# Two-layer graph network: source blocks padded to one tile, the edge-feature product formed in the sort, a new order in the edge pass

## What was changed

1. A source block is padded to a unit of one tile, not two: 1660 tiles and 415 groups in the layer-0 and send passes. The sums of each tile are then added by themselves (four additions per group, not two), and each tile has its own block number.
2. The sort multiplies the 65 edge features by `w4` and scatters the 128 products with attribute 0 and the five fields: rows of 134 floats for 70. The layer-0 pass adds the products by a matmul with the identity, and no longer turns the features.
3. In the layer-0 pass the copies of the fields move from VectorE to ScalarE, the one-hots are made four groups ahead instead of five, `sum_up` waits for all additions of the group before, and VectorE's order becomes limit(g+2), addition, products(g+2), three additions, one-hots(g+4), dots(g+2), arguments(g+3), sources(g+5).

```diff
-UNIT = (2, 4)
+UNIT = (1, 4)
...
-SRC_1, SRC_HI, DST_LO, DST, DROW = 65, 66, 67, 68, 69
+FIRST_ATTR, SRC_1, SRC_HI, DST_LO, DST, DROW = 128, 129, 130, 131, 132, 133
+SW = 134
...
 # sort, TensorE
+                def turn_attr(at, ahead):
+                    q = at.slot(SLOTS, ahead)
...
+                    wait(pe, attr_t_ready, at.g(ahead))
+                    for j in range(G):
+                        last = t.transpose(ps_attr[0:c.ef, j * P:(j + 1) * P], raw[:, q, j, 0:c.ef], c.ident[:, :])
+                    last.then_inc(attr_turned, 1)
+
+                def product(at):
+                    pe.wait_ge(attr_t_ready, at.g(1))
...
+                    for j in range(G):
+                        last = t.matmul(ps_y[at.slot(2)][:, j, :], attr_t[:, at.slot(2), j * P:(j + 1) * P], c.w4[:, :],
+                                        start=True, stop=True)
+                    last.then_inc(y_ready, 1)
...
+                def body(at):
+                    if at.has(0):
+                        prefix(at)
+                    if at.has(1):
+                        turn_attr(at, 1)
+                    if at.has(0):
+                        product(at)
...
 # sort, ScalarE
+                def evacuate_attr(at, ahead):
...
+                    nc.scalar.activation(attr_t[:, at.slot(2, ahead), :], ps_attr[0:c.ef, :], ACT.Copy).then_inc(attr_t_ready, 1)
...
-                    act.wait_ge(edge_in[q], at.uses(SLOTS) * 16 + (16 if at.last else 0))
+                    wait(act, edge_done[q], at.uses(SLOTS, 0, -1) * (16 * G))
+                    nc.scalar.activation(edge[:, q, :, FIRST_ATTR], raw[:, q, :, 0], ACT.Copy).then_inc(first_ready, 1)
                     nc.scalar.activation(edge[:, q, :, SRC_1:DST],
                                          lo[:, :, at.tiles()].rearrange("p f g -> p g f"), ACT.Copy)
                     nc.scalar.activation(edge_i[:, q, :, DST], ends[:, 1, at.tiles()], ACT.Copy)
+                    act.wait_ge(y_ready, at.g(1))
+                    nc.scalar.activation(edge[:, q, :, 0:P], ps_y[at.slot(2)], ACT.Copy).then_inc(y_out, 1)
...
 # layer 0, GpSimd
                     pool.wait_ge(row_in[q], at.uses(4) * 16)
-                    wait(pool, pre_ready, at.g(1 - 4))
...
 # layer 0, ScalarE: attention(1), evacuate_hot(4), exponential(3), then
-                    if at.has(5):
-                        evacuate_attr(at, 5)
+                    if at.has(4):
+                        fields(at, 4)
...
 # layer 0, VectorE
-                    v.tensor_tensor(dest, dest, ps_sum[at.slot(2)][:, j * ZW:(j + 1) * ZW], ALU.add).then_inc(added, 1)
+                    v.tensor_tensor(dest, dest, ps_sum[j // 2][:, j % 2 * ZW:(j % 2 + 1) * ZW], ALU.add).then_inc(added, 1)
...
-                    v.tensor_copy(c.meta[:, at.tiles(ahead), :], row[:, q, :, SRC_1:DST_LO + 1])
-                    v.tensor_copy(c.where[:, at.tiles(ahead)], row_i[:, q, :, DROW]).then_inc(fields_ready, 1)
...
                     if at.has(2):
                         limit_features(at, 2)
-                    if at.has(3):
-                        arguments(at, 3)
+                    if at.has(0):
+                        add_sums(at, blocks, 0)
                     if at.has(2):
                         products(at, 2)
                     if at.has(0):
-                        add_sums(at, blocks, 0)
+                        for j in range(1, PER):
+                            add_sums(at, blocks, j)
+                    if at.has(4):
+                        hots(at, 4)
                     if at.has(2):
                         dots(at, 2)
-                    if at.has(0):
-                        for j in range(1, PER):
-                            add_sums(at, blocks, j)
+                    if at.has(3):
+                        arguments(at, 3)
                     if at.has(5):
                         sources(at, 5)
-                    if at.has(5):
-                        hots(at, 5)
...
 # layer 0, TensorE
-                        last = t_.matmul(ps_ag[t][:, j, 0:d], attr_t[:, t, j * P:(j + 1) * P], c.w4[:, :],
-                                         start=False, stop=True)
+                        last = t_.matmul(ps_ag[t][:, j, 0:d], c.ident[:, :], row[:, q, j, 0:d], start=False, stop=True)
...
-                    wait(pe, added, at.g(ahead + 1 - 2) * PER + 1 if at.groups is None or at.u + ahead >= 2 else 0)
+                    pe.wait_ge(added, at.g(ahead) * G + 1)
...
-                    if at.has(5):
-                        turn_attr(at, 5)
+                    if at.has(4):
+                        turn_hot(at, 4)
                     if at.has(1):
                         sum_up(at, 1)
                     if at.has(4):
                         look_up(at, 4)
-                    if at.has(5):
-                        turn_hot(at, 5)
```

More of the change, by code:

```diff
@@ L62, in gnn @@
     nb, hid, ef = pl.nb, pl.hid, pl.ef
-    assert d == P and ef == SRC_1 and attr == ef + META
+    assert d == P == FIRST_ATTR
     c = Shared()
@@ L73, in gnn @@
     c.TW = TW = T_META + hid + d
-    c.rows_s = nc.dram_tensor("rows_by_source", [pl.dump[0] + G * P, attr], f32).ap()
+    c.rows_s = nc.dram_tensor("rows_by_source", [pl.dump[0] + G * P, SW], f32).ap()
     c.rows_d = nc.dram_tensor("rows_by_target", [pl.dump[1] + 4 * G * P, TW], f32).ap()
@@ L94, in gnn @@
         c.iota_b = sb("iota_b", [P, P], bf16)
-        c.minus_half = sb("minus_half", [P, P])
+        c.minus_half = sb("minus_half", [P, nb])
         c.part = sb("part", [P, 1])
@@ L123, in gnn @@
         c.b2_col = sb("b2_col", [P, 1])
-        c.blk = sb("blk", [1, 2, pl.map], i32)
+        c.blk = [sb(f"blk{k}", [1, -(-n // P) * P], i32) for k, n in enumerate(pl.units)]
         c.hn = sb("hn", [P, nb, d])
@@ L141, in gnn @@
         c.fill_d = sb("fill_d", [P, G, TW])
-        with nc.sbuf_tensor("fill_s", [P, G, attr], f32) as c.fill_s:
+        with nc.sbuf_tensor("fill_s", [P, G, SW], f32) as c.fill_s:
             setup_phase(nc, c)
@@ L246, in _ @@
                 v.tensor_scalar(c.part1[:, :], c.part_i[:, :], 1, None, ALU.add).then_inc(s_const, 1)
-                v.tensor_scalar(c.minus_half[:, :], c.iota_i[:, :], -1.0, -0.5, ALU.mult, ALU.add).then_inc(s_const, 1)
+                v.tensor_scalar(c.minus_half[:, :], c.iota_i[:, 0:nb], -1.0, -0.5, ALU.mult, ALU.add).then_inc(s_const, 1)
                 v.tensor_scalar(c.dump_s[:, :], c.part_i[:, :], pl.dump[0], None, ALU.add).then_inc(s_const, 1)
@@ L316, in sort_phase @@
         row_i = s.sb("row_i", [P, SLOTS, 2, G], i32)
-        edge = s.sb("edge", [P, SLOTS, G, attr])
+        raw = s.sb("raw", [P, SLOTS, G, attr])
+        attr_t = s.sb("attr_t", [c.ef, 2, G * P])
+        edge = s.sb("edge", [P, SLOTS, G, SW])
         edge_i = edge[:, :, :, :].bitcast(i32)
@@ L320, in sort_phase @@
         add = [s.bank(f"add{u}")[:, 0:2 * nb].rearrange("p (k n) -> p k n", k=2) for u in range(U)]
+        ps_attr = s.bank("ps_attr")
+        ps_y = [s.bank(f"ps_y{u}")[:, :].rearrange("p (g n) -> p g n", g=G) for u in range(2)]
         edge_done = [s.sem(f"edge_done{q}") for q in range(SLOTS)]
-        edge_in = [s.sem(f"edge_in{q}") for q in range(SLOTS)]
+        raw_in = [s.sem(f"raw_in{q}") for q in range(SLOTS)]
         (s_ends, s_tails, s_pad, s_key, s_cnt, s_sign, s_tot, s_base, s_bot, s_blkw, s_blkr) = s.sems(
@@ L341, in _ @@
                 sp.wait_ge(s_blkw, 32)
-                sp.dma_start(c.blk[0:1, :, :], c.blk_dram.rearrange("(a k) r -> a k r", a=1)).then_inc(s_blkr, 16)
-                sp.wait_ge(s_blkr, 16)
+                for k in range(2):
+                    sp.dma_start(c.blk[k][0:1, :], c.blk_dram[k:k + 1, 0:c.blk[k].shape[1]]).then_inc(s_blkr, 16)
+                sp.wait_ge(s_blkr, 32)
             @block.vector
@@ L349, in _ @@
                 v.memset(ends[:, :, :], nb * P).then_inc(s_pad, 1)
-                v.memset(edge[:, :, :, :], 0.0).then_inc(s_pad, 1)
+                v.memset(raw[:, :, :, :], 0.0).then_inc(s_pad, 1)
                 v.memset(c.accd[:, c.LAST, :], 0.0).then_inc(s_pad, 1)
@@ L411, in _ @@
                 link(v.tensor_copy(last_run[:, :, :], need[:, :, :]))
-                link(v.tensor_scalar(odd[:, :], last_run[:, 0, :], 1, None, ALU.bitwise_and))
-                link(v.tensor_scalar(last_run[:, 0, :], last_run[:, 0, :], 1, 8, ALU.logical_shift_right, ALU.logical_shift_left))
+                link(v.tensor_scalar(odd[:, :], last_run[:, 0, :], G // UNIT[0] - 1, None, ALU.bitwise_and))
+                link(v.tensor_scalar(last_run[:, 0, :], last_run[:, 0, :], 2, 9, ALU.logical_shift_right, ALU.logical_shift_left))
                 link(v.tensor_tensor(last_run[:, 0, :], last_run[:, 0, :], odd[:, :], ALU.bitwise_or))
@@ L449, in sort_phase @@
         (row_cast, rank_a, rank_b, run_ready, hot_ready, prefix_ready, row_bits_b, row_bits_c, row_bits_e, row_ready,
-         fields_ready, filled_s, x_in, pool_step) = s.sems(
```

(102 more changed lines are left out.)

3 lines of the change are left out of this document (removed).

## The computation

```python
# layer 0: messages summed by SOURCE
ni, nj = x[src], x[tgt]
mask = (edge_attr[:, 0:1] < 8)
f = elu(concat([ni, nj, ni - nj, edge_attr[:, :65]]) @ Wf + bf) * mask
a = tanh(((ni @ Wq) * (f @ Wk) * scale) @ Wa)
z = exp(a) / exp(segment_sum(a, src))[src] * f
x = x + (x + segment_sum(z, src)) @ Wu + bu
# layer 1: messages summed by TARGET, with self loops
h = gelu(concat([x[src], x[tgt]]) @ w1 + b1)
ew = sigmoid(h @ w2 + b2)                 # self loops weigh 1
norm = dinv[src] * ew * dinv[tgt]         # dinv from the summed weights
x = x + segment_sum((x @ conv_w)[src] * norm, tgt) + conv_b
```

## The kernel as it stood

| | before |
|---|---|
| median time | 8666.07 us |
| profiled execution: time, span | 8672.47 us, 8670.7 us |
| busy, share of the span: TensorE / VectorE / ScalarE / GpSimd | 57% / 60% / 44% / 72% |
| indirect DMAs issued by GpSimd: sort / layer 0 / send | 1612 / 1708 / 1708 |
| GpSimd in the rows of these issues, busy + idle: sort | 1563.6 + 686.9 us |
| layer 0 | 1619.1 + 649.8 us |
| send | 1640.2 + 666.3 us |
| granted TensorE clock, sort (400 to 2200 us) and layer 0 (3500 to 4400 us) | 1.00 of full |
| send (5100 to 6900 us) | 0.50 of full |

### One profiled run, no edit

The page is one execution under the profiler, slowest core; times in us unless marked ns, Lnnn a source line. Parts: engine busy times, 40 slices in busy tenths (PEclk is TensorE's granted clock), DMA queues, the critical chain, the costliest instruction groups (busy, mean ns, idle before and its releaser), DMA issues. The chain is left out here.

```text
span 8670.7 us, 194488 instructions
## 1 busy us (share of the span) xinstructions
PE 4983.3 (57%) x44832; PEld 4148.8 (48%) x44833; DVE 5234.4 (60%) x18608; ACT 3812.9 (44%) x11245; POOL 6235.7 (72%) x6844
## 2 busy tenths in 40 slices
PE   0222222222388888888874544445554488878887
PEld 0111111111277777777763444444444466657776
DVE  6666666666677777777766222222222377778888
ACT  3000000000277777777762222222222355558887
POOL 0777777777377777777762777777777766669998
PEclk9999999999999999999996555555555588889999
DMA  4222222222153333333350222222222233338887
GB/s 154 56 57 56 57 56 57 56 57 56 43 172 81 81 81 81 81 81 81 81 76 20 79 80 79 79 80 79 80 79 79 81 72 71 73 70 209 207 207 196
DMA packets 904036, 762.90 MB, mean 88 GB/s; under 512 B 352948, under 2 KB 810867, under 8 KB 903988
## 3 DMA queue, kind: packets, MB, share of 16 engines
q1 hardware_dynamic: 692698, 392.17, 18.2%
q0 software_dynamic: 188224, 341.43, 13.5%
q10 hardware_dynamic: 23066, 28.74, 1.0%
HBM read 479.93 MB, written 281.95 MB: 88 GB/s over the span
## 5 line engine op out<-in xcount | busy, mean ns | idle before, releaser
L1357 POOL DMA_INDIRECT rows_by_target<-send_msg,send_want x1708 | 1640.2, 960 | 666.3 <-issue 519.1
L1022 POOL DMA_INDIRECT layer_bt<-table_b,layer_row x1708 | 1619.1, 948 | 649.8 <-issue 514.0
L592 POOL DMA_INDIRECT rows_by_source<-sort_edge,sort_row_i x1612 | 1563.6, 970 | 686.9 <-issue 479.1
L1421 PE MATMUL send_ps_x<-lut_x,send_hot_t 128*128 x5124 | 896.5, 364 | 1065.0 <-ACT send_msg L1382 1051.6
L1421 PEld LDWEIGHTS send_ps_x<-lut_x,send_hot_t 128*128 128x128 bf16 x5124 | 685.9, 139 | 1230.1 <-issue 1176.7
L1401 DVE COPY send_msg<-send_ps_x 128x384 f32<-128x384 f32 x427 | 238.0, 557 | 1598.9 <-DMA rows_by_target<-send_msg,send_want 1598.9
L553 PE MATMUL sort_pre<-sort_hot,earlier_b 128*128 128x392 bf16 x403 | 204.2, 507 | 1536.2 <-DVE sort_hot L491 1536.2
L1203 PE MATMUL layer_ps_ag<-lut,layer_hot_t 128*128 x5124 | 871.1, 277 | 312.4 <-DVE layer_prod L1113 305.6
L573 ACT ACTIVATE sort_edge<-sort_lo 128x12 f32 (+1 forms) x403 | 87.5, 217 | 1919.0 <-DMA sort_edge<-edge_attr 1873.5
L1786 POOL TENSOR_SCALAR target_hot<-iota,target_dest,target_weight 128x128 f32<-128x128 f32 x902 | 784.1, 877 | 104.1 <-DVE target_weight L1874 97.2
L553 PEld LDWEIGHTS sort_pre<-sort_hot,earlier_b 128*128 128x128 bf16 x403 | 41.9, 104 | 1621.3 <-DVE sort_hot L491 830.8
(11 more groups left out here) (237 smaller groups left out, 13401.0 us busy)
## 6 DMA issues: line engine op xcount, KB each, us to landing
target_msg<-rows_by_target SPq DMA_DIRECT2D x451, 256.0 KB, 3.8
weights_row<-rows_by_target SPq DMA_DIRECT2D x451, 136.0 KB, 2.6
layer_row<-rows_by_source SPq DMA_DIRECT2D x427, 140.0 KB
target_line<-sources_by_target SPq DMA_DIRECT2D x451, 128.0 KB, 3.4
sort_edge<-edge_attr SPq DMA_DIRECT2D x402, 140.0 KB, 2.4
layer_bt<-table_b,layer_row POOLq DMA_INDIRECT x1708
rows_by_target<-send_msg,send_want POOLq DMA_INDIRECT x1708, 2.4
rows_by_source<-sort_edge,sort_row_i POOLq DMA_INDIRECT x1612, 2.3
```

The lines of the kernel that those rows point to most:

```text
L592: nc.gpsimd.indirect_dma_start(c.rows_s[:, :], bass.IndirectOffsetOnAxis(row_i[:, q, 0, j:j + 1], 0), edge[:, q, j, :], None).then_inc(edg ...
L1022: nc.gpsimd.indirect_dma_start(bt[:, q, j, :], None, c.tab_b[0:pl.n, :], bass.IndirectOffsetOnAxis(row_i[:, q, j, DST:DST + 1], 0)).then_i ...
L1357: nc.gpsimd.indirect_dma_start(c.rows_d[:, :], bass.IndirectOffsetOnAxis(want[:, q, j:j + 1], 0), msg[:, q, j, :], None).then_inc(sent[q], 16)
L1421: last = t_.matmul(ps_x[t][:, j, 0:W], hot_t[:, t, j * P:(j + 1) * P], c.lut_x[:, bass.ds(blocks[j // UNIT[0]] * (3 * W) + k * W, W)], sta ...
```

## Forecast, written ahead of the run

GpSimd's indirect DMAs were to pace sort and send, and VectorE's loop of about 5.33 us per group layer 0. Terms +77 (layer 0), -61 (send), +2 (sort, setup) gave +18 us: 8685 us, range 8585 to 8775.

## On the chip

Run time went up by 0.74%.

The changed kernel takes 8732.3 us (median of 4 runs, 8728.73 to 8734.29) against 8667.07 us for the kernel before: a ratio of 1.0074, 95% interval 1.0057 to 1.0092. It is slower by 65 us. The profiled execution of it spans 8732.5 us (8670.7 before).

A forecast was written before the change was run, and what follows sets the result against it.

The forecast's parts named there:

- layer 0 (+77 us): Layer-0 pass: VectorE's loop of about 5.33 us paces, 415 x 5.33 = 2212 us against 427 x 5.0 = 2135.
- send (-61 us): Send pass: stays paced by GpSimd and loses 12 groups of 5.05 us each, 61 us.
- the terms that the forecast lists: Layer-0 loop: limit, product, additions, one-hots 3.2 us together; transposes 0.7, copy 0.6, exponential 0.69, handovers 0.1; about 5.33 claimed.
- the three chained additions: Layer-0 loop on VectorE: three additions at 0.28 us plus a handover, 0.9 us together.
- The price of the loop: Layer-0 pass: 2212 us with the loop pacing against 2135 us at GpSimd's pace, +77 us.
- The sort's new work: Sort: turning and multiplying edge features and three more ScalarE copies lie beside GpSimd's issues; +2 us with setup.
- The passes by target stay as they are: Passes by target, after the last scatter: given no term in the forecast's sum.
- TensorE's saved transposes: Layer-0 pass: transposes saved on TensorE buy nothing, as TensorE is not the limit.
- The forecast's other side: Layer-0 loop closes under GpSimd's 5.0 us as handovers overlap; both passes shed 12 groups, 8545 us; faster by over 0.2%: 0.38.

## Review

### Why the prediction was right in its direction and low in its size

The change made the kernel 65 us slower, 8732.3 us, where 8685 us, 18 us slower, was forecast.

The main cause of the slowdown is the new order of the layer-0 pass. On VectorE the arguments of a group stand last in a turn and the limit of the same group first in the next, with ScalarE's exponential between, and ScalarE makes the copy of the turned one-hots ahead of that exponential. VectorE waits for the exponential 0.73 us in each of 415 groups, and a group takes 5.33 us where GpSimd's four gathers need 5.0. With the arguments moved ahead of the dots and the exponential ahead of the copy, and all the same work, the kernel took 8600.3 us: 132 us less. The first move alone gave 8748.43 us and the second alone 8714.94, since two loops through the two places are nearly equal.

The direction came out right in part by luck. The forecast drew it from layer 0 (+77 us) against send (-61 us); measured, these are +60.8 and -60.9 us and cancel. The 62 us left in the profiled execution are the sort's 42, 17 in the passes by target and 3 in the node update, which the forecast put at 2 us in all.

Step by step:

- GpSimd's issues pace the send pass, which sheds 12 groups, 61 us. Right: it measured 60.9 us.
- Layer 0 becomes paced by a loop of VectorE, TensorE and ScalarE of 5.33 us per group, 2212 us in all. The loop is right: 5.33 us and 2213 us measured. That the figure fits so closely is luck: the terms that the forecast lists add up to 5.29 us, not to the 5.33 that it wrote and went on with. Two of them were off in opposite ways: the three chained additions take 1.06 us until the one-hots start, not 0.9, and the exponential starts 0.1 us before the copy has ended. The price of the loop was put at +77 us and measured +61, because 427 x 5.0 = 2135 us is less than the pass took before, 2152 us from first to last gather: in its last six groups GpSimd stood three times, for 4.0, 5.5 and 5.4 us, until a group's rows had been loaded.
- The sort's new work lies beside GpSimd's issues and costs +2 us with the setup. This step failed: it measured +42 us. The new work does lie beside the issues, but the turn of VectorE moved against GpSimd's, and a multiplication of VectorE with both operands in SBUF now runs at the start of more issues. There the issue takes 1.285 us instead of 0.958, and the mean of 1612 went from 970 to 997 ns. With the ranks summed in PSUM, so that this multiplication has one operand there, and the rest as it was, the kernel took 8699.52 us, 33 us less, and the mean was 975 ns.
  The Trainium skill says, in "SBUF — State Buffer", section "Who interferes with whom", that a VectorE instruction with two SBUF inputs contends with a GpSimd instruction that reads SBUF. The trace agrees with that rule: the issue has its row numbers, an SBUF tile, among its inputs, and the delay is there with two SBUF operands (1.285 us) and gone with one (0.958 us).
- The passes by target stay as they are. This term, put at nothing, failed too: they took 17 us more after the last scatter (1811.4 for 1794.2 us), and between 1810 and 1813 us in each kernel that has the change. Some 5 us of it lie between the last scatter and GpSimd's first one-hot of the next pass (14.9 for 9.5 us), and 12 in the last pass (866.7 for 854.9 us between GpSimd's first and last one-hot). Their code is the same but for register loads from a split tile; what moved them was not tried and stays open.
- TensorE's saved transposes buy nothing in layer 0. Right: its busy time there fell from 768 to 655 us in 900, and the pass grew.

The forecast's other side, GpSimd still pacing both passes at 8545 us, is what the two moves together nearly reach: 8600.3 us, with the sort's 42 us and the 17 us at the end still in it.

Why VectorE's turns in the sort moved against GpSimd's is only argued, not shown: in the changed kernel VectorE waits for TensorE's sums, which now stand behind the new transposes and products, in 167 turns for 58 us in all (300 to 2180 us), and before the change it waited for the scatter's DMA but for no other engine.

### What to carry to other kernels

Where one engine paces a pass by its issues, any other engine's loop has to be checked around its whole round, through every engine that it passes, and not by busy time: VectorE was 81% busy in layer 0 after the change and set the pace; with the two moves it was 89% busy and did not. Put independent work between a step and the step that needs its answer from another engine, on both engines: here it took one move on VectorE and one on ScalarE, worth 132 us together, while the first alone cost 16 us and the second alone gave 17. In a pass that lives from GpSimd's indirect DMAs, keep VectorE's long instructions to one SBUF operand where PSUM can hold the other: here that gave 33 us.

### What the runs showed of the hardware that was not expected

- An indirect DMA's issue on GpSimd is held up by a VectorE multiplication with two SBUF operands that is running as it begins: 0.958 us grows to 1.285 us with a multiplication of 0.56 us begun 0.1 us earlier. With one operand in PSUM and the same start the issue took 0.958 us. One that begins 0.6 to 0.9 us into an issue does nothing to it (0.958 us).
- TensorE's granted clock in the sort fell from 1.00 to 0.56 in 400 to 1400 us, that is mostly to the lower of its two levels, 1.2 GHz, with TensorE busy 717 us of 1000 for 260 before. In layer 0 of the same kernel it was 1.00 with TensorE busy 655 us of 900. The four transposes of a group's edge features took 1.06 us in that sort, and 0.60 us in layer 0 of the kernel before, at 1.00. GpSimd's issues paced the sort all the same: with the ranks summed in PSUM it was within 8 us of before, at a granted clock of 0.59 over the same stretch.
